# The low part of V formed on GpSimd at the end of its slot, with the biased V in two buffers

## The edit

`v_low` moves from VectorE's instruction stream to GpSimd's: in a slot it now stands last, behind `mask_signs`; in the part before the slots its four instances stand between the rotary steps. `vraw` gets two buffers, and `v_lo` is signalled by GpSimd.

```diff
...
 BATCH_PAIRS, BATCH_PJ, BATCH_VP = ITERS * ITER_PAIRS, ITERS * ITER_PJ, ITERS * ITER_VP
 
 
-SCORE_RING, TP_RING, RAW_RING, VRAW_RING, GU_RING, ACC_RING, Y_RING = 2, 2, 3, 1, 2, 4, 1
+SCORE_RING, TP_RING, RAW_RING, VRAW_RING, GU_RING, ACC_RING, Y_RING = 2, 2, 3, 2, 2, 4, 1
 WS_RING, E_RING = 2, 4
 
 E_AT = [sum(P * (TILES - E_RING + 1 + r) for r in range(i)) for i in range(E_RING + 1)]
...
         swp = sb("swp", [P, RAW_RING, HALF])
         part = sb("part", [P, RAW_RING, HALF])
         w_stage = sb("w_stage", [P, WS_RING, W_CHUNK])
-        vraw = sb("vraw", [P, 2, 2 * DH])
+        vraw = sb("vraw", [P, VRAW_RING, 2, 2 * DH])
         e_sb = sb("e_sb", [P, E_AT[-1]])
         sg = sb("sg", [P, E_AT[-1]], BF16)
         bias_sb = sb("bias_sb", [P, 2, BIAS_W])
...
 
             def v_high(n, ring, unit):
                 act.wait_ge(vraw_ready, n + 1)
-                copy(v_sb[:, ring, 0, 2 * unit:2 * unit + 2, :], vraw[:, :, :]).then_inc(v_hi, 1)
+                copy(v_sb[:, ring, 0, 2 * unit:2 * unit + 2, :], vraw[:, unit % VRAW_RING]).then_inc(v_hi, 1)
 
             def signs(tile, it):
 
...
 
                 return nc.vector.tensor_tensor(dst, whole, high.bitcast(F32), ALU.subtract)
 
-            for s, depth in ((negmax_ready, SCORE_RING), (wt_lo, TP_RING), (v_lo, VRAW_RING), (ws_lo, WS_RING),
+            for s, depth in ((negmax_ready, SCORE_RING), (wt_lo, TP_RING), (ws_lo, WS_RING),
                              (h_ready, GU_RING), (lt_lo, TP_RING), (acc_done, ACC_RING), (y_done, Y_RING)):
                 dve.sem_inc(s, depth)
 
...
                 nc.vector.scalar_tensor_tensor(part[:, ring, :], src, bias, cos_t[:, cols], ALU.add, ALU.mult)\
                     .then_inc(raw_ready, 1)
 
-            def v_bias(n, ring, bank=None):
+            def v_bias(n, ring, unit, bank=None):
                 dve.wait_ge(vp_ready, n + 1)
                 dve.wait_ge(v_lo, n + 1)
                 bank = mb if bank is None else bank
                 for j in range(2):
-                    last = nc.vector.tensor_tensor(vraw[:, j, :], bank[:, 256 * j:256 * (j + 1)],
+                    last = nc.vector.tensor_tensor(vraw[:, unit % VRAW_RING, j, :], bank[:, 256 * j:256 * (j + 1)],
                                                    bias_sb[:, ring, 0:2 * DH], ALU.add)
                 last.then_inc(vraw_ready, 1)
-
-            def v_low(n, ring, unit):
-                dve.wait_ge(v_hi, n + 1)
-                at = slice(2 * unit, 2 * unit + 2)
-                low(v_sb[:, ring, 1, at, :], vraw[:, :, :], v_sb[:, ring, 0, at, :]).then_inc(v_lo, 1)
 
             def weights_high(n, loads, pair_ring, chunk, ring):
                 dve.wait_ge(ws_in[ring], loads * 16)
...
                 projected_out = s % 2 == 0 and s >= 4 and not (last and s - 4 >= SLOTS)
                 if not (last and s + 1 >= SLOTS):
                     maxima(s + 1, it)
-                vp = vp_at(s - 2, last)
-                if vp:
-                    n, pair, unit = vp
-                    v_low(it * ITER_VP + n, pair % 2, unit)
                 if projected_out:
                     z_low((s - 4) // 2, it)
                 pj = pj_at(s - 1, last)
...
                     n, pair, unit = vp
                     if unit == 0:
                         dve.wait_ge(bias_in[pair % 2], it * 16 + 16 * (pair // 2 + 1))
-                    v_bias(it * ITER_VP + n, pair % 2)
+                    v_bias(it * ITER_VP + n, pair % 2, unit)
                 ws = w_split_at(s)
                 if ws:
                     k, chunk = ws
...
             dve.wait_ge(const_in, 16 * CONSTS)
             with dve.Fori(0, BATCH) as b:
                 def first_v_bias(unit):
-                    v_bias(b * BATCH_VP + unit, 0, first_v_bank(unit))
+                    v_bias(b * BATCH_VP + unit, 0, unit, first_v_bank(unit))
 
                 def first_rotate_parts(c):
                     rotate_parts(b * BATCH_PJ + c, c, 0, first_qk_bank(c))
-
-                def first_v_low(unit):
-                    v_low(b * BATCH_VP + unit, 0, unit)
 
                 dve.wait_ge(bias_in[0], b * (16 * PAIRS // 2) + 16)
                 dve.wait_ge(y_done, b * 4 + Y_RING)
...
                 first_rotate_parts(1)
                 first_v_bias(0)
                 first_rotate_parts(2)
-                first_v_low(0)
                 first_v_bias(1)
                 first_rotate_parts(3)
-                first_v_low(1)
                 first_v_bias(2)
-                first_v_low(2)
                 first_v_bias(3)
                 maxima(0, b * ITERS)
                 negate(0, b * ITERS)
-                first_v_low(3)
                 for s in range(FIRST_SLOT):
                     slot(s, b * ITERS, False)
                     if s == 0:
...
                         n = b * 4 + 2 * c + j
                         dve.wait_ge(y_done, n + 1)
                         for k in range(2):
-                            last = nc.vector.tensor_tensor(vraw[:, k, :], tp[:, j, 256 * k:256 * (k + 1)], sdn_sb[:, :], ALU.mult)
+                            last = nc.vector.tensor_tensor(vraw[:, 0, k, :], tp[:, j, 256 * k:256 * (k + 1)], sdn_sb[:, :], ALU.mult)
                         last.then_inc(y_scaled, 1)
                         dve.wait_ge(y_scaled, n + 1)
                         rows = acc[:, 4 * c + 2 * j:4 * c + 2 * j + 2, :]
-                        nc.vector.tensor_tensor(rows, rows, vraw[:, :, :], ALU.add).then_inc(y_done, 1)
+                        nc.vector.tensor_tensor(rows, rows, vraw[:, 0], ALU.add).then_inc(y_done, 1)
 
                 for u in range(HT + 2):
                     hidden(u)
...
 
         @block.gpsimd
         def _(pool):
-            for s, depth in ((qk_lo, RAW_RING), (h_lo, GU_RING)):
+            for s, depth in ((qk_lo, RAW_RING), (v_lo, VRAW_RING), (h_lo, GU_RING)):
                 pool.sem_inc(s, depth)
 
             for r in range(2):
...
                 at = slice(HALF * (c // 2), HALF * (c // 2 + 1))
                 nc.gpsimd.tensor_tensor(qk[:, ring, c % 2, 1, at], swp[:, c % RAW_RING, :],
                                         qk[:, ring, c % 2, 0, at].bitcast(F32), ALU.subtract).then_inc(qk_lo, 1)
+
+            def v_low(n, ring, unit):
+                pool.wait_ge(v_hi, n + 1)
+                at = slice(2 * unit, 2 * unit + 2)
+                nc.gpsimd.tensor_tensor(v_sb[:, ring, 1, at, :], vraw[:, unit % VRAW_RING],
+                                        v_sb[:, ring, 0, at, :].bitcast(F32), ALU.subtract).then_inc(v_lo, 1)
 
             def weights(tile, it):
 
...
                     weights(s, it)
                 if not (last and s + 2 >= SLOTS):
                     mask_signs(s + 2, it)
+                vp = vp_at(s - 2, last)
+                if vp:
+                    n, pair, unit = vp
+                    v_low(it * ITER_VP + n, pair % 2, unit)
 
             with pool.Fori(0, BATCH) as b:
                 def first_add(c):
...
                 first_add(0)
                 first_add(1)
                 first_low(0)
+                v_low(b * BATCH_VP, 0, 0)
                 first_low(1)
+                v_low(b * BATCH_VP + 1, 0, 1)
                 first_add(2)
                 mask_signs(0, b * ITERS)
                 mask_signs(1, b * ITERS)
                 first_low(2)
                 first_add(3)
+                v_low(b * BATCH_VP + 2, 0, 2)
                 first_low(3)
+                v_low(b * BATCH_VP + 3, 0, 3)
                 for s in range(FIRST_SLOT):
                     slot(s, b * ITERS, False)
                 with pool.Fori(0, ITERS - 1) as g:
```

## What the kernel has to compute

```python
x = x + attn(layernorm(x))    # (4, 1024, 256) f32; 16 heads of 128
x = x + ffn(layernorm(x))     # 256 -> 704 -> 256, quantised weights
# attn
q = einsum('bpd,hde->bphe', x, W_Q) + b_Q     # k, v alike; q and k get rotary
v = einsum('bpd,hde->bphe', x, W_V) + b_V
scores = where(causal, q k^T / sqrt(128), 0)
sgn = sign(scores); w = sgn * exp(sgn * scores - max|scores|)
out = sum over heads of (w / (sum|w| + 1e-6)) v W_O + b_O
```

## Where the time went without the edit

| | before |
|---|---|
| median of 3 runs | 2373.08 us |
| the profiled execution's own time | 2375.33 us |
| its span | 2373.4 us |
| TensorE busy | 2189.9 us (92%) |
| VectorE busy | 1966.4 us (83%) |
| ScalarE busy | 1713.1 us (72%) |
| GpSimd busy | 1707.0 us (72%) |
| mean granted TensorE clock | 0.975 |
| chain that ended last | PE 49%, issue 23%, DVE 14%, POOL 7%, ACT 5%, DMA 1% |

### One profiled run, no edit

The page is one execution under the profiler, slowest core; times in us unless marked ns, Lnnn a source line. Parts: engine busy times, 40 slices in busy tenths (PEclk is TensorE's granted clock), DMA queues, the critical chain, the costliest instruction groups (busy, mean ns, idle before and its releaser), DMA issues.

```text
span 2373.4 us, 50177 instructions
## 1 busy us (share of the span) xinstructions
PE 2189.9 (92%) x14352; PEld 1965.2 (83%) x14352; DVE 1966.4 (83%) x4936; ACT 1713.1 (72%) x3651; POOL 1707.0 (72%) x1849
## 2 busy tenths in 40 slices
PE   5999999988899999998989999999798999999978
PEld 4888888877688888887768888888787888888867
DVE  6888889985788888898479898889757889888974
ACT  3887878883488787888358787788745878788863
POOL 3888878872588888886268888788526888788842
PEclk8999999999899999999989999999898999999989
DMA  4222222221222221222022222222202222122221
GB/s 126 52 57 49 56 57 56 53 67 45 55 57 57 53 57 50 55 57 81 27 69 54 51 54 55 57 54 55 72 27 71 57 57 54 48 56 52 57 67 36
DMA packets 83770, 134.77 MB, mean 57 GB/s; under 512 B 11936, under 2 KB 29984, under 8 KB 83488
## 3 DMA queue, kind: packets, MB, share of 16 engines
q1 hardware_dynamic: 83488, 131.29, 20.9%
HBM read 59.94 MB, written 4.19 MB: 27 GB/s over the span
## 4 chain that ended last, share of the span: by engine, by line
PE 49%; issue 23%; DVE 14%; POOL 7%; ACT 5%; DMA 1%; DVEq 0%; ACTq 0%; POOLq 0%; SPq 0%
PE zp L383 17%; PE mb L383 15%; PE sc L383 10%; PE tp L442 6%; DVE e_sb L805 3%; DVE part L770 3%; POOL v_sb L1086 3%; DVE raw L768 2%; DVE wt L723 2%; ACT sg L600 2%; ACT e_sb L606 1%; POOL e_sb L1036 1%; POOL sg L1017 1%; DVE zt L723 1%; DVE acc L826 1%
## 5 line engine op out<-in xcount | busy, mean ns | idle before, releaser
L1036 POOL TENSOR_TENSOR e_sb<-e_sb,sg 128x128 f32<-128x128 f32 (+7 forms) x512 | 698.5, 1364 | 170.8 <-ACT e_sb L606 170.8
L383 PE MATMUL sc<-qk 128*128 128x512 f32 (+2 forms) x2304 | 558.1, 369 | 18.8 <-DVE neg_max L811 16.1
L383 PE MATMUL zp<-wt,v_sb 128*128 128x256 f32 x3840 | 516.6, 288 | 18.0 <-DVE acc L826 17.9
L383 PEld LDWEIGHTS zp<-wt,v_sb 128*128 128x128 f32 x3840 | 499.5, 196 | 31.7 <-issue 16.6
L805 DVE CUSTOM_DVE_ANT_0 e_sb<-sc,sg 128x128 f32<-128x128 f32 (+7 forms) x512 | 383.9, 750 | 96.9 <-POOL sg L1017 94.2
L383 PEld LDWEIGHTS sc<-qk 128*128 128x128 f32 x2304 | 379.1, 191 | 72.8 <-DVE neg_max L811 18.1
L723 DVE TENSOR_TENSOR wt<-tp,wt 128x512 fp32r<-128x512 f32 (+3 forms) x768 | 400.4, 548 | 42.5 <-ACT wt L583 35.3
L606 ACT ACTIVATE e_sb<-e_sb,neg_max 128x128 f32<-128x128 f32 (+7 forms) x512 | 397.4, 776 | 36.6 <-DVE neg_max L811 36.6
L583 ACT ACTIVATE wt<-tp 128x512 fp32r<-128x512 f32 (+3 forms) x768 | 347.3, 488 | 88.9 <-PE tp L442 83.6
L600 ACT ACTIVATE sg<-sc 128x128 bf16<-128x128 f32 (+7 forms) x512 | 334.1, 652 | 102.9 <-PE sc L383 102.1
L1024 POOL TENSOR_TENSOR swp<-swp,part 128x512 f32<-128x512 f32 x256 | 333.6, 1303 | 73.3 <-DMA swp<-raw 73.1
(11 more groups left out here) (76 smaller groups left out, 2851.9 us busy)
## 6 DMA issues: line engine op xcount, KB each, us to landing
swp<-raw SPq DMA_DIRECT2D x512, 128.0 KB, 2.3
w_stage<-w_attn SPq DMA_DIRECT2D x136, 256.0 KB, 3.2
e_sb<-x SPq DMA_DIRECT2D x5, 1024.0 KB, 5.6
bias_sb<-biases SPq DMA_DIRECT2D x34, 130.0 KB, 2.2
acc<-x SPq DMA_DIRECT2D x4, 1024.0 KB, 5.7
out<-acc SPq DMA_DIRECT2D x8, 512.0 KB, 3.5
swp<-w_gu SPq DMA_DIRECT2D x8, 352.0 KB, 3.3
raw<-w_gu SPq DMA_DIRECT2D x8, 352.0 KB, 5.5
```

The source lines that it names most:

```text
L383: last = nc.tensor.matmul(dst, stat[a], mov[c], start=start and n == 0, stop=stop and n == 2, skip_group_check=not check)
L1036: nc.gpsimd.tensor_tensor(e, e, sg_tile(tile), ALU.mult).then_inc(w_ready, 1)
```

## Measured

Slower: a run takes 1.6% more time than it did.

| | before | after |
|---|---|---|
| median, runs of one comparison | 2369.61 us (4 runs) | 2408.53 us (4 runs) |
| ratio to before | | 1.0157, 95% interval 1.0137 to 1.0177 |
| the profiled execution's own time | 2375.33 us | 2412.60 us |
| its span | 2373.4 us | 2410.6 us |
| VectorE busy | 1966.4 us | 1887.6 us |

What follows compares the result with a forecast made beforehand. The prediction took TensorE to bound the slots and summed 2373 + 15 (boundaries with a weight split) + 6 (batch starts) = 2394 us, lowered to 2388 us for later idle time; range 2366 to 2403 us.

Steps and rivals of the forecast that it cites:

- TensorE bounds the slots, so VectorE's relief buys little: At the boundary of two heads, TensorE's work follows almost without a gap, so VectorE's 0.73 us of relief buys little.
- The first moved subtraction makes the rotary product about 0.8 us late: In slot 0, GpSimd's moved subtraction precedes chunk 3's low part; VectorE's rotary product waits for that, coming about 0.8 us later.
- At boundaries without a split the slack covers it: At head boundaries where no weight split follows, TensorE's slack, some 0.2 us, was claimed to cover the delay.
- 0.55 us lost in each of 28 boundaries with a split, 15 us: At 28 head boundaries with a weight split, VectorE runs without pause and TensorE loses 0.55 us each: 15 us.
- 1.5 us net at each batch start, 6 us: At each of 4 batch starts, two more subtractions precede the first weights: 1.5 us net each, 6 us.
- Part is taken up by later idle time, so 2388 instead of 2394 us: Over the whole kernel, later idle time usually takes up part of a delay, so 2388 us instead of the summed 2394.

## Review

### Why the loss was larger than predicted

The cause of the measured 38.9 us: at each of the 28 boundaries of heads at which VectorE also splits a chunk of weights (a cast for its high part, a subtraction for its low part), TensorE loses 1.2 us, 34 us in all. There VectorE's rotary product waits longer for GpSimd's low part of K and Q, which now stands behind a low part of V, and behind that the weight cast runs into GpSimd's next low part of V and takes 1.20 us instead of 0.41. The four batch starts add about 6 us in the trace, and small recoveries take about 3 us back. The kernel took 2408.53 us; 2388 us were predicted, with 2403 us as the upper end.

Below, the even and the odd low part are the two low parts of V that fall on one boundary: the even one stands in GpSimd's stream ahead of the low part of K and Q, the odd one lies beside VectorE's weight split.

- *TensorE bounds the slots, so VectorE's relief buys little*: right as far as the traces go. VectorE's busy time fell by 79 us, and at the boundaries without a split TensorE took as long as before.
- *The first moved subtraction makes the rotary product about 0.8 us late*: right. It came 0.69 us later, behind a wait of 1.39 us. The relieved VectorE only arrived earlier at the same wait.
- *At boundaries without a split the slack covers it*: right, 6.25 us against 6.26 us before from the 24 matmuls that weigh V to the next slot's transposes.
- *0.55 us lost in each of 28 boundaries with a split, 15 us*: this is the step that failed, by its size; it came to 1.2 us and 34 us. It counted the wait alone. With the wait kept and the cast free, in the run that put the batch starts back and moved the odd low part one slot on, the rotary product came 0.71 us late and the boundary lost 0.47 us, near the forecast. In the changed kernel it lost 1.23 us. The difference of 0.76 us is nearly the cast's lengthening of 0.79 us. Before, the cast began at 206.00 us, when GpSimd's mask of signs had just ended (205.95 us); now the second low part of V lies 1.30 us long over it. The prediction named the weight split, but never laid the second low part of V beside it, and it spoke of contention between the two engines only as something that the move would take away. The trace before held the sign of it: in slot 0 of this boundary VectorE's low part of V took 1.25 us beside GpSimd's rotary add, and GpSimd's low part of chunk 2 behind that took 1.73 us; in slot 1 VectorE's low part of V and GpSimd's of chunk 3 hardly overlapped, and took 0.73 and 1.30 us.
- *1.5 us net at each batch start, 6 us*: right in size: TensorE's delay against before grew by 6.3 us at the four starts. With VectorE making V's four low parts at the starts again, the delay there was gone, and the time was about 4 us less by medians that are not clearly apart. Part of the mechanism was missed: TensorE idled 3.16 us, and the next 8.6 us ran at a mean granted clock of 0.60, between its levels of 1.2 and 2.4 GHz, where the stretch from the same matmul on had 0.88. The kernel before had one stretch at the lower level there, until 639.2 us; the new idle time brought a second.
- *Part is taken up by later idle time, so 2388 instead of 2394 us*: not borne out. The delay fell by about 3 us in all outside the batch starts. The largest fall, 1.8 us near 310 us, also stands (2.0 us) in the run with the batch starts and the even low part back on VectorE, which had hardly a delay to give back; so even this is no sign that idle time takes up delay. Why nothing of a step of 1.2 us is taken up in the following slots was not tested.

That VectorE's lateness makes TensorE's loss can be followed in four kernels at one such boundary. Counted from the 24 matmuls, the low part of z, for which TensorE's output projection waits, came 1.30 us later than before in the changed kernel and, with the batch starts put back, 0.48 us later with the even low part back on VectorE, 0.96 us later with the odd one back, and 0.54 us later with the odd one a slot later on GpSimd; TensorE lost 1.23, 0.41, 0.90 and 0.47 us.

The two causes are tied, and their shares hold only in this order: with the wait removed (even low part back on VectorE) the cast came earlier and took 0.66 us, but then the subtraction for the chunk's low part was held, 1.52 us instead of 0.67, and 0.41 us a boundary were lost; the kernel was 8.2 us slower than before. With the odd low part back on VectorE instead, the cast took 0.42 us, the rotary product came 1.13 us later than before, and 0.90 us were lost. Only one of the causes at a time was taken away; a kernel with both low parts on GpSimd and neither the wait nor the overlap was not tried. Nor were the two buffers alone.

The Trainium skill, "SBUF — State Buffer", section "Who interferes with whom", says that VectorE and GpSimd share one pair of SBUF ports as an exclusive lock: a copy or cast of VectorE in its two-port mode and a GpSimd operation block each other, so do a VectorE operation with two SBUF inputs and a GpSimd operation that reads SBUF, and the one that started first keeps the pair. The traces agree: the cast that began 0.39 us behind GpSimd's low part ended 0.29 us behind the end of it (211.47 against 211.18 us). The cast of 1.64 us, which had 1.35 us of overlap, and the one of 0.66 us, which had 0.38 us, also ended 0.28 to 0.29 us behind the GpSimd operation, so they did not merely run at a lower rate. VectorE's rotary product, which reads PSUM, kept its 0.75 us beside GpSimd's work.

### What to carry to other kernels

Moving an operation to an engine with more idle time is a change of order on that engine: list what stands behind its new place, and who waits for it, before counting relief. Then lay the moved operation's new interval over the other engine's timeline: where casts or two-input subtractions of VectorE overlap with SBUF work of GpSimd, as here, count them as if on one engine. GpSimd's average of 72% busy told nothing here; the boundaries decided, and only those at which VectorE had a weight split to do as well and so no pause left to catch up. An operation put later instead, out of the way of one overlap, can make the next: with the odd low part one slot later the split boundary lost less (0.47 us), and the kernel was 57 us slower than before.

### What the runs showed of the hardware

- A VectorE cast of 128x512 f32 took 0.41 to 0.42 us alone, 1.20 us beside a GpSimd subtraction of 1.30 us that had started 0.39 us earlier, and 1.64 us beside a GpSimd multiplication that had started 0.06 us earlier and took 1.41 us.
- In three such meetings (0.38, 0.91 and 1.35 us of overlap) the cast ended 0.28 to 0.29 us behind the end of the GpSimd operation.
- Which side pays depends on who was first: a cast that started 0.06 us ahead of GpSimd's multiplication kept 0.42 us, and the multiplication took 1.62 instead of 1.41 us; VectorE's subtraction that started 0.15 us ahead of GpSimd's kept 0.73 us, and GpSimd's took 1.75 instead of 1.30 us.
- An idle time of 3.16 us of TensorE at a batch start was followed by 8.6 us at a mean granted clock of 0.60, in which six 128x512 matmuls took 2.76 us; they took 1.54 us at a granted clock of 1.00.
